# Edge counts of a graph layer built transposed, in strips of 64 destinations from joint keys, with degrees from two-column products

**Trace summary.** One profiled execution on the slowest core, in us unless ns is written; L12 is line 12 of the kernel. 1 busy time (PEld: TensorE's weight loads), 2 busy tenths in 40 slices (PEclk: granted clock), 3 DMA queues, 4 the chain that ended last, 5 costly groups with the idle time before them and its releaser, 6 DMA issues.

```text
span 1062.3 us, 14830 instructions
## 1 busy us (share of the span) xinstructions
PE 934.7 (88%) x5037; PEld 738.9 (70%) x5037; DVE 729.5 (69%) x1298; ACT 400.7 (38%) x726; POOL 364.7 (34%) x411
## 2 busy tenths in 40 slices
PE   2979999999999999799788899897898989976993
PEld 1735565566888887688667888786887868774771
DVE  7466887876126658722566897988988956762687
ACT  2201011011121220411556776776777646114550
POOL 4420000000310015043103884668557576105562
PEclk9989999999899999899999998999999999956996
DMA  7210000000110002449910033030330050614450
GB/s 242 80 39 1 1 1 0 1 1 1 40 40 1 1 1 80 147 131 304 296 26 3 8 81 80 15 81 9 80 86 9 7 184 13 264 69 128 136 154 17
DMA packets 24419, 75.80 MB, mean 71 GB/s; under 512 B 5326, under 2 KB 5494, under 8 KB 22053
## 3 DMA queue, kind: packets, MB, share of 16 engines
q1 hardware_dynamic: 19076, 61.10, 17.9%
q0 software_dynamic: 4080, 11.48, 3.6%
q10 hardware_dynamic: 1200, 2.40, 1.0%
HBM read 51.75 MB, written 22.62 MB: 70 GB/s over the span
## 4 chain that ended last, share of the span: by engine, by line
PE 70%; DVE 17%; ACT 5%; issue 3%; POOL 3%; DMA 1%; DVEq 0%; POOLq 0%; SPq 0%; ACTq 0%
PE psum L824 11%; PE psum L894 10%; PE psum L835 8%; PE psum L953 6%; PE psum L910 4%; PE psum L1001 4%; PE psum L1022 3%; PE psum L1044 3%; PE psum L1023 3%; PE psum L1002 3%; DVE pr_l L1809 3%; PE psum L1040 3%; DVE piece_neg L1748 3%; PE psum L1169 2%; PE psum L1182 2%
## 5 line engine op out<-in xcount | busy, mean ns | idle before, releaser
L686 POOL CAST pr_h<-pr 128x626 fp32r<-128x626 f32 (+3 forms) x160 | 147.4, 929 | 154.1 <-ACT pr L1337 151.4
L1748 DVE TENSOR_REDUCE piece_neg<-psum 128x1 f32<-128x626 f32 (+3 forms) x160 | 127.7, 805 | 45.4 <-PE psum L1002 44.5
L1809 DVE TENSOR_TENSOR pr_l<-pr,pr_h 128x626 fp32r<-128x626 f32 (+3 forms) x160 | 148.4, 932 | 13.4 <-POOL pr_h L686 13.0
L1337 ACT ACTIVATE pr<-psum 128x626 f32<-128x626 f32 (+3 forms) x160 | 111.0, 694 | 98.3 <-PE psum L1023 97.1
L1581 DVE TENSOR_SCALAR hot_src<-iota,edge_t 125x1280 bf16<-125x1280 f16 x177 | 100.8, 570 | 36.4 <-PE psum L894 19.1
L1240 ACT ACTIVATE psum<-psum,piece_neg 128x626 f32<-128x626 f32 (+3 forms) x160 | 120.3, 752 | 9.1 <-DVE piece_neg L1748 8.1
L894 PE MATMUL psum<-hot_src,hot_dst 125*128 125x512 bf16 x531 | 112.2, 354 | 8.6 <-DVE hot_dst L1583 8.6
L704 POOL CAST w_h<-stage 128x2048 fp32r<-128x2048 f32 x8 | 15.5, 1934 | 280.4 <-PE psum L824 227.1
L894 PEld LDWEIGHTS psum<-hot_src,hot_dst 125*128 125x128 bf16 x531 | 40.7, 99 | 76.6 <-DVE hot_dst L1583 50.5
L1044 PE MATMUL psum<-pr_l,val 128*64 128x314 f32 (+3 forms) x320 | 74.5, 314 | 15.1 <-DVE pr_l L1809 14.5
L1040 PE MATMUL psum<-pr_h,val 128*128 128x314 f32 (+3 forms) x320 | 74.5, 314 | 3.7 <-ACT sums L1224 3.7
(11 more groups left out here) (357 smaller groups left out, 2227.7 us busy)
## 6 DMA issues: line engine op xcount, KB each, us to landing
stage<-in_w_all SPq DMA_DIRECT2D x10, 1024.0 KB, 4.8
qk_dram<-big SPq DMA_DIRECT2D x32, 320.0 KB, 4.5
experts<-in_w_experts SPq DMA_DIRECT2D x8, 1024.0 KB, 9.3
big<-qk_dram SPq DMA_DIRECT2D x20, 320.0 KB, 8.1
stack_x<-qk_dram SPq DMA_DIRECT2D x12, 320.0 KB, 7.4
big<-qk_dram SPq DMA_DIRECT2D x5, 640.0 KB, 4.8
acc<-in_x SPq DMA_DIRECT2D x9, 256.0 KB, 4.6
x_dram<-acc SPq DMA_DIRECT2D x9, 256.0 KB
```

The costliest lines, as they stand in the source:

```text
L686: pool.tensor_copy(pr_h[0:r, i % DEEP, 0:w], pr[0:r, i % DEEP, 0:w]).then_inc(s_phi, 1)
L1337: act.activation(pr[0:r, i % DEEP, 0:w], o_[0:r, at0:at1], ACT.Exp).then_inc(drained["S"], 1)
L1748: dve.tensor_reduce(piece_neg[0:rows(a), h % 2, a, c:c + 1], o_[0:rows(a), at0:at1], AX.X, ALU.max, negate=True) \
L1809: dve.tensor_tensor(pr_l[0:r, i % DEEP, 0:w], pr[0:r, i % DEEP, 0:w], pr_h[0:r, i % DEEP, 0:w].bitcast(F32), ALU.subtract).then_inc(s_plo, 1)
```

**Starting point.**

- time, median of 3: 1061.61 us (1061.26 to 1063.68)
- the profiled execution: its time, its span: 1064.31 us, 1062.3 us
- busy: TensorE (PE), VectorE (DVE), ScalarE (ACT), GpSimd (POOL): 934.7, 729.5, 400.7, 364.7 us
- granted TensorE clock, mean: 0.949 of full speed
- from 60 to 262 us (202 us): PE, DVE, ACT, POOL busy: 192.64, 157.09, 24.83, 5.83 us

**Computes.**

```python
# x (1250, 512), src and dst (20000,), sorted by dst
xn = _layernorm(x)
msg = xn[src]
agg = segment_sum(msg, dst, num_segments=1250)
deg = segment_sum(ones(20000), dst, num_segments=1250)
h_neigh = agg / maximum(deg, 1.0)[:, None]
gnn = relu(xn @ W_self.T + h_neigh @ W_neigh.T + b)
x = x + gnn + mix(xn)
x = x + ffn(_layernorm(x))
```

**Patch.** The counts are now built transposed, sources on the partitions. A source is split into tile number (src >> 7) and place in the tile (src & 127). An edge has the place, and a joint key 1280 * (src >> 7) + dst. For a strip of 64 destinations the one-hot of the key is 640 wide (ten source tiles by 64 destinations, 16-bit integers compared after a subtraction), the one-hot of the place 128 wide; their product is at once the turned counts of the strip. A tile has two strips, and a visit two products instead of three. A trip takes ten chunks, with ten buffers and a counter each way. The transposes, the copy of the counts and the low part are gone; ScalarE writes the counts twice (rounded and plain), and the plain copy is used only if a tile has over 4,096 edges' worth of chunks. The degree is a product of the turned counts with two columns of ones. The first chunk and the number of trips of each strip are packed in twelve words, which the engines load once. TensorE's order becomes: self products of tile t, counts of tile t, neighbour sums of tile t-1. ScalarE takes over the scaling of x by one plus the inverse deviation.

```diff
-HB = 3
+HB = 10
+WD = 64
+SW = T * WD
+STRIPS = NP // WD
+HOT_PIECES = [[(0, 512), (512, SW)], [(0, 384), (384, SW)]]
...
+        keys = place("keys", [P, T, WD], I16, o)
+        hot_key = place("hot_key", [P, HB, SW], BF16, o)
+        hot_lo = place("hot_lo", [P, HB, P], BF16, o + 12800)
...
+        def span_values(eng):
+            words = [eng.value_load(span_i[0:1, i:i + 1], min_val=0, max_val=(1 << 24) - 1) for i in range(12)]
+            return ([(words[g // 3] >> (8 * (g % 3))) & 255 for g in range(STRIPS)],
+                    [(words[7 + g // 4] >> (6 * (g % 4))) & 63 for g in range(STRIPS)])
...
+            pool.iota(keys[:, :, :], [[NP, T], [1, WD]], 0, 0, allow_small_or_imprecise_dtypes=True).then_inc(s_setup, 1)
...
+            def histogram(t):
+                o_ = begin(("hist", t))
+                if t >= 2:
+                    pe.wait_ge(s_deg, t - 1)
+                for c0 in (0, 512, 1024):
+                    pe.matmul(o_[:, c0:c0 + 2], zero16[:, 0:P], zero16[:, 0:2], start=True, stop=True)
+                for half in range(2):
+                    with pe.Fori(0, pe.snap(trips[2 * t + half]).with_bounds(min_val=0, max_val=CH // HB), 1):
+                        for b in range(HB):
+                            pe.reg_add(ticket, ticket, 1)
+                            pe.wait_ge(s_hot, pe.snap(ticket))
+                            for c0, c1 in HOT_PIECES[half]:
+                                last = pe.matmul(o_[:, half * SW + c0:half * SW + c1], hot_lo[0:CE, b, :], hot_key[0:CE, b, c0:c1],
+                                                 start=False, stop=True, skip_group_check=True)
+                            last.then_inc(s_hotfree, 1)
...
+            def aggregate(v):
...
+                for j in range(T):
+                    a = adj_h[0:rows(j), j, 0:r]
+                    pe.matmul(o_, a, y_h[0:rows(j), j, :], start=j == 0, stop=False, skip_group_check=True)
+                    pe.matmul(deg, a, ones_r[0:rows(j), :], start=j == 0, stop=False, skip_group_check=True)
+                for j in range(T):
+                    pe.matmul(o_, adj_h[0:rows(j), j, 0:r], y_l[0:rows(j), j, :], start=False, stop=False,
+                              skip_group_check=True)
...
             for t in range(T + 1):
                 if t < T:
...
+                    self_product(t)
+                    histogram(t)
                 if t:
...
+                    aggregate(t - 1)
-                if t < T:
-                    wait_drained(pe, ("hist", t))
-                    o_ = begin(("AT", t))
-                    for j in range(T):
-                        last = pe.transpose(o_[:, chunk(j)], counts[:, chunk(j)], ident[:, :])
-                    end(last, ("AT", t))
...
+                act.activation(by_strip(adj_h), strips_of(o_), ACT.Copy).then_inc(s_adj, 1)
+                act.activation(by_strip(adj_f), strips_of(o_), ACT.Copy).then_inc(s_adj, 1)
...
+            firsts, trips = span_values(dve)
...
+            def one_hots(g):
+
+                c_first = dve.snap(firsts[g]).with_bounds(min_val=0, max_val=CH - 1)
+                c_end = dve.snap(c_first + trips[g] * HB).with_bounds(min_val=0, max_val=CH - 1 + HB)
+                with dve.Fori(c_first, c_end, HB) as c:
+                    for b in range(HB):
                         dve.reg_add(ticket, ticket, 1)
...
+                        dve.wait_ge(s_hotfree, dve.snap(ticket))
+                        dve.tensor_scalar(hot_key[0:CE, b, :], keys[0:CE, :, :].rearrange("p j w -> p (j w)"),
+                                          edge_t[:, 1, bass.ds(c + b, 1)], -float(g * WD), ALU.subtract, ALU.is_equal)
+                        dve.tensor_scalar(hot_lo[0:CE, b, :], iota16[0:CE, :], edge_t[:, 0, bass.ds(c + b, 1)], None, ALU.is_equal) \
+                           .then_inc(s_hot, 1)
+
+            for t in range(T):
+                one_hots(2 * t)
                 if t >= 2:
                     finish_tile(t - 2)
...
+                one_hots(2 * t + 1)
+                keep_self(t)
+            finish_tile(T - 2)
+            finish_tile(T - 1)
```

More of the change, by code:

```diff
@@ L19 @@
 F16 = mybir.dt.float16
+I16 = mybir.dt.int16
 I32 = mybir.dt.int32
@@ L33 @@
 PIECES = [(0, 512), (512, 1024), (1024, NP)]
-COUNT_PIECES = [(0, 512), (512, 1024), (1024, NP + 2)]
-HB = 3
+HB = 10
[3 more added lines that the diff above has]
+HOT_PIECES = [[(0, 512), (512, SW)], [(0, 384), (384, SW)]]
 CE = 125
 CH = E // CE
-FEW = 4096 // CE
+FEW = 4096 // (CE * HB)
 CP = CH // 2
@@ L105, in gps_layer @@
         prob = place("prob", [P, 2, NP], F32, r_p)
-        adj_h = place("adj_h", [P, NP], F32R, r_p)
-        adj_l = place("adj_l", [P, NP], F32R, r_p + 5120)
+        adj_h = place("adj_h", [P, T, P], F32R, r_p)
+        adj_f = place("adj_f", [P, T, P], F32, r_p + 5120)
         scaled = place("scaled", [P, KC, D], F32, r_p)
@@ L114, in gps_layer @@
         col_acc = place("col_acc", [P, NP], F32, o)
-        counts = place("counts", [P, NP + 2], F32, o); o += 5152
-        hot_src = place("hot_src", [P, HB, NP + 2], BF16, o)
+        keys = place("keys", [P, T, WD], I16, o)
+        iota16 = place("iota16", [P, P], F16, o + 1280); o += 5120
+        hot_key = place("hot_key", [P, HB, SW], BF16, o)
+        hot_lo = place("hot_lo", [P, HB, P], BF16, o + 12800)
         bv_rep_h = place("bv_rep_h", [P, KC, P], F32R, o)
[L118 to L123, removed]
-        edge_i = place("edge_i", [CP, 4, CE], I32, o)
-        edge_f = place("edge_f", [CP, 4, CE], F32, o + 2016); o += 4032
-        work1 = place("work1", [P, D], F32, o); o += 2048
+        bv_rep_l = place("bv_rep_l", [P, KC, P], F32R, o + 2048)
+        bn_work = place("bn_work", [P, 2, D], F32, o + 4096)
+        bias_row_h = place("bias_row_h", [P, D], F32R, o + 4096)
+        bias_row_l = place("bias_row_l", [P, D], F32R, o + 6144)
+        edge_i = place("edge_i", [CP, 4, CE], I32, o)
+        edge_f = place("edge_f", [CP, 4, CE], F32, o + 2016)
+        edge_p = place("edge_p", [CP, 4, CE], I32, o + 4032)
+        edge_d = place("edge_d", [CP, 2, CE], F32, o + 6048); o += 15360
+        own_s = place("own_s", [P, 2, D], F32, o)
+        work1 = place("work1", [P, D], F32, o); o += 4096
         assert o <= r_over + 40960
@@ L165, in gps_layer @@
         o = at[0]
-        edge_t = small("edge_t", [CE, 2, CH + HB - 1], F32)
+        edge_t = small("edge_t", [CE, 2, CH + 2 * HB], F32)
         before_end = place("before_end", [P, NB, NE], F32, o)
@@ L186, in gps_layer @@
         bt = small("bt", [P, KC], F32)
-        tile_lo = small("tile_lo", [T, 2], F32)
-        span = small("span", [T, 4], F32)
-        span_i = small("span_i", [T, 3], I32)
+        strip_lo = small("strip_lo", [STRIPS, 2], F32)
+        span = small("span", [STRIPS, 4], F32)
+        places = small("places", [1, 41], F32)
+        spans = small("spans", [1, 41], F32)
+        span_words = small("span_words", [1, 12], F32)
+        span_i = small("span_i", [1, 12], I32)
+        ones_r = small("ones_r", [P, 2], F32R)
+        deg_s = small("deg_s", [P, T], F32)
         o = r_over + 16384
[L192 to L195, removed]
+        diag = place("diag", [CP, 4, CP], F32, o + 1536)
+        cover = place("cover", [STRIPS, CH], F32, o + 2816)
+        cover2 = place("cover2", [STRIPS, CH], F32, o + 3456)
+        chunk_no = place("chunk_no", [STRIPS, CH], F32, o + 4096)
         o = r_p + 36864
@@ L285, in gps_layer @@
         book("ranges", "W1")
+        book("spans", "W0")
         for t in range(T):
-            book(("hist", t), "W0")
-            book(("AT", t), "W1")
+            book(("hist", t), "W%d" % ((t + 1) % 2))
             book(("self", t), "N0")
@@ L384, in gps_layer @@
         s_hi = sem("hi_written")
-        s_hot = [sem("onehots_ready%d" % i) for i in range(HB)]
-        s_hotfree = [sem("onehots_used%d" % i) for i in range(HB)]
-        s_deg = sem("degrees_read")
+        s_hot, s_hotfree = sem("onehots_ready"), sem("onehots_used")
+        s_gain_u, s_bounds = sem("gain_ready"), sem("strip_bounds")
+        s_gained, s_adj = sem("x_with_xn"), sem("counts_in_sbuf")
+        s_degf, s_deg = sem("degrees_filled"), sem("degrees_read")
         s_gain, s_fold = sem("fold_scaled"), sem("fold_split")
@@ L432, in gps_layer, with by_strip, strips_of, visits_of @@
         EARLY, MIDDLE, LATE = [3, 4], [0, 1, 2], [5, 6, 7]
+        def by_strip(adj):
+            return adj[:, :, :].rearrange("p j (h w) -> p h j w", h=2)
+        def strips_of(o_):
+            return o_[:, 0:NP].rearrange("p (h j w) -> p h j w", h=2, j=T)
+        def span_values(eng):
+            words = [eng.value_load(span_i[0:1, i:i + 1], min_val=0, max_val=(1 << 24) - 1) for i in range(12)]
+            return ([(words[g // 3] >> (8 * (g % 3))) & 255 for g in range(STRIPS)],
+                    [(words[7 + g // 4] >> (6 * (g % 4))) & 63 for g in range(STRIPS)])
+        def visits_of(eng):
```

(173 more changed lines are left out.)

4 lines of the change are left out of this document (2 added, 2 removed).

**Forecast.** TensorE should set the cycle, with ten buffers hiding VectorE: -29 us over eight cycles, -7 first two tiles, about -1 end, +2 last tile, sum -35. Predicted 1026 us, range 1011 to 1046.

**After the run.** Run time went down by 3.9%.

The change took the kernel from 1061.73 us (median of 4) to 1020.47 us (1019.49 to 1024.21, 4 runs): a ratio of 0.9614, 95% interval 0.9591 to 0.9637. The profiled execution took 1019.49 us, its span is 1017.7 us, with the same mean granted clock as before, 0.949.

What follows compares the result with a forecast made beforehand.

Steps and rivals of the forecast that it cites:

- the cycles: Counts and neighbour sums: a destination tile costs 15.6 to 16 us against 19.6, about -29 us over eight cycles.
- the start: Ahead of the first counts: packed bounds cost a few register loads, about as much as the first gap now.
- the end: End of the counts and neighbour sums stage: about -1 us.
- the integer comparison: VectorE's one-hots: pair about 0.44 us if integers match half floats; if four times slower, 0.95 us, kernel about 1098 us.
- A visit: TensorE's counts: 640 columns at the self products' rate take 0.31 us, 20 visits 6.1 us a tile.
- Closing products and loop registers: TensorE's cycle in the counts and neighbour sums: 0.8 us a cycle.
- The degrees: TensorE's cycle: ten degree products at 0.12 us each, +1.2 us.
- the first two tiles: Counts of the first two tiles stay VectorE's, 11 us each instead of 14 to 15: -7 us.

**Why the prediction was right, and where its terms were off.**

The time fell by 41.3 us, 3.9%, where 35 were forecast: the mechanism held (a tile's cost goes from VectorE's pace plus TensorE's other work to TensorE's work alone), but three terms (the cycles, the start and the end) were off, and one (a later y) was missing.

**The main cause.** Before, each tile of 128 destinations cost 19.6 us, of which 10.95 were count products paced by VectorE at 0.61 us a chunk. TensorE waited for each pair of one-hots, as a chunk's three weight loads in the order of time show (in brackets the wait ahead of them):

```profile
170.43 0.33 PEld L894 LDWEIGHTS psum<-hot_src,hot_dst 125*128 125x128 bf16 x3 [0.29 <-DVE hot_dst L1583]
```

After it a tile costs 14.6 us and TensorE is busy all through. Two things made that together. Ten buffers let VectorE fill a whole strip while TensorE does neighbour and self products: with the credit cut to three and nothing else changed, the cycle was 20.65 us and the kernel took 1073.59 us, 0.8% more than the kernel before took beside it (1065.03). And VectorE's pair fell from 0.61 to 0.46 us: with one comparison doubled, so that the pair cost 0.62 us again, the cycle was 16.2 us and the kernel took 1042.04 us, by its ratio 17.7 us more than the changed kernel. That TensorE sets the cycle was shown by doubling the degree products: 0.117 us each by ten by ten tiles is 11.7 us, and 11.6 were measured. The turned order of TensorE's work (self products ahead of the counts) was not tried by itself, so what it gives in the cycles is not shown.

**Right: the integer comparison.** The forecast took the pair at 0.44 us from a straight line through two lengths of half floats, and feared that integers with two operations run four times slower. 640 keys took 381 ns, the line's value, and the pair 0.46 us. The Trainium skill, "VectorE: DVE Perf Modes", section "What auto-detection actually checks", makes the fastest mode depend on tensors of 16 bits with step one and on a single source and a destination in SBUF whose outermost sizes are even or equal; it asks for the width and not for float, and of a second operation it says nothing. The trace agrees: neither the integers nor the second operation cost time.

**Too small: what the cycles gain.** Forecast 15.6 to 16 us, measured 14.6. A visit took TensorE 0.28 us, not 0.31 (20 in 5.63 us). The rate from which it was taken, 0.24 us for 512 columns, is that of a group of twelve self products with its slower first one; the products behind the first follow each other every 0.2275 us, which for 640 columns gives 0.284. Closing products and loop registers took about 0.2 us in a cycle, not 0.8. The degrees were right: the high half of the sums went from 0.2275 to 0.344 us a step, 0.117 for each product of two columns, 0.12 forecast. Over the stretch of eight cycles 40.0 us were saved, not 27; a part of that is the first tile's self products (2.9 us), which now run outside it.

**Wrong: the start.** It was said that the packed words cost a few register loads, about as much as the first gap before. Of the first gap before, 7.1 us, only some 1.5 were register loads (two of them): VectorE's first comparison took 4.18 us instead of 0.55, until GpSimd's split of a weight, begun 0.66 us earlier, was over. After, the twelve loads (0.61 us from one to the next, 7.6 us with the longer first one) outlast that split and hold the first counts, which start 9.5 us behind the last y, 2.4 more than before. With ten of the twelve loads moved behind the start of the first strip, the first counts came only 2.7 us sooner, since the comparison then stood behind GpSimd again and took 3.96 us.

**Missed: y ends 3.3 us later.** The forecast put nothing on the work ahead of the stage. VectorE's six operations on the edges (1.9 us, where one of 0.42 stood) come before the first low part of x transposed, so TensorE's next transposes begin 1.5 us later; they also take 4.4 us where they took 2.6. Together with the first products behind them that is 2.9 of the 3.3 us. With the operations moved behind, the transposes began in time (26.43 us, before 26.66) and took 4.4 us all the same. Why they take so long stays open.

**Wrong: the end.** Forecast -1, measured +2.6. With the self products moved ahead of the counts, nothing stands between the sums of the last two tiles: TensorE stood for 2.6 us while ScalarE wrote the last counts twice, and then ran the last sums at a granted clock of 0.53 over their first 5.8 us, 8.9 us instead of 5.9. Before, self products filled that place, and the clock stayed at 1.00. With the last tile's self products alone put back into that place, the clock stayed at 1.00 and the last sums took 5.9 us.

The misses at both ends, +8.3 us against a forecast of -1, took back most of what the cycles and the first two tiles (-9.0 for -7) gave beyond the forecast; that the sum came within 6 us is partly luck.

**What to carry to other kernels.**

Where one engine paces another in a burst and then idles, look at its share of the whole cycle: buffers deep enough to work through the other engine's next stage turn a sum into a maximum. Here they were worth more (49 us) than the cheaper operation (17.7 us), and both were needed for the whole gain. Price the first pass and the last pass of a loop by themselves; read what ended the gap there before you assume that a new wait will fit into it. When an order is turned round, look for the place at the end where the work that used to fill a gap is gone.

**What the hardware showed that was not expected.**

A 16-bit comparison of VectorE that began while GpSimd's split (4.5 us) was running was not over until shortly after it: 4.18 us instead of 0.55 in the kernel before, 3.96 instead of 0.38 in the changed kernel with most register loads moved later; they ended 0.35 and 0.19 us behind the split. The Trainium skill, "SBUF — State Buffer", section "Who interferes with whom", says of VectorE's two-port modes that the engine that issues first has the ports shared with GpSimd for the whole instruction and the other is blocked; these runs agree.

A load of one word from SBUF into a register of VectorE took 0.49 us, 0.61 from one to the next. A wait of 2.6 us was followed by the lower level of TensorE's clock (granted 0.53 over 5.8 us) at the end of this stage, and its removal by 1.00. The fall does not come at once each time: with the register loads moved later, the last sums ran at 1.00 for 1.3 us behind the same wait and at 0.50 after that.
